# A conv block in fp32 on eight cores: the two rows of the h=1 gate go between the first three taps

## The chip, the cores and the metric

One Trainium2 chip, all 8 NeuronCores. Each core runs the same program on its own eighth of the input; there is no exchange between cores. The time is the device time in microseconds of the slowest core, median of several runs. 522.55 us is the median before, from 3 runs (522.0 to 523.71).

## What is computed

```python
def _L0_conv_ref(x, g_norm, w_in, b_in, w_dw, b_dw, w_out, b_out):
    y = _rmsnorm2d(x, g_norm)                          # over the 128 channels
    ab = einsum('oc,bcft->boft', w_in, y) + b_in       # 128 -> 512
    a, b = (ab[:, :H], ab[:, H:])                      # H = 256
    y = a * sigmoid(b)
    y = conv(y, w_dw, 3x3, padding=[(1, 1), (2, 0)], feature_group_count=H) + b_dw
    y = silu(y)
    out = einsum('co,boft->bcft', w_out, y) + b_out    # 256 -> 128
    return x + out
```

x is (4, 128, 128, 512) in fp32: batch, channels, rows F, tokens T. Each core takes one batch item and half of its rows (64 and one more for the conv's edge).

## The kernel before

Channels lie on the 128 partitions. The work goes in pairs of rows (`ROWS = 2`, 128x1024 elements): 33 fronts (normalise, project, gate) and 32 pairs of the conv and the output projection. The 256 gated channels are two halves: h=0 goes through the depthwise conv on TensorE (block matrices, line 881, after DMAs have laid y0 out anew), h=1 through the conv on VectorE, as 9 taps. Every fp32 product on TensorE is three matmuls of high and low parts, `three_pass`, line 799 for the in-projection into p_b (the sigmoid's argument) and p_a, lines 903 and 917 for the out-projection of h=1 and h=0 into p_o. GpSimd makes the low parts, ScalarE the high parts, tanh, silu and some squares.

What the h=1 half does on VectorE:

- `gate1(m)`, line 707: for each of the two rows of front m, (p_a + bias) * sig into a row of y1, 128x512 each. y1 has six row slots. It waits for TensorE's a_ready and ScalarE's sig_ready. Its y1_ready is waited for by TensorE (`project_a(m + 1, 0)`, which overwrites p_a, needs both rows) and by ScalarE (the tanh of the next front's h=1, which overwrites sig).
- `first_tap(m)` on ScalarE, line 499: the first of the 9 products of pair m, y1 * weight into p_tap, two rows of PSUM. It waits for tap_done of all eight taps of the pair before, since there is one p_tap.
- `tap(m, i)`, i = 0 to 7, line 725: p_tap + y1 * weight back into p_tap, 128x1024; the last one (i = 7) writes z1 in SBUF instead. Each waits for the one before, tap 0 for first_tap. When the rows that it reads wrap round y1's six slots (`tap_runs`), which befalls the kh=1 products of every third pair, that is first_tap and taps 0 and 1, it is two instructions of 128x512.
- `gate0(m)`, line 692: the same as gate1 for h=0, one instruction of 128x1024.
- `add_residual(m, r)`, line 738: p_o + bias + x for a row of the output, 128x512, which TensorE's next row of the out-projection (`project_s1`, one p_o) and the store on SyncE's queue wait for.

Each engine's order is written out by hand, as a loop over steps s = 1 to 32. In step s VectorE does front s's gate1, the eight taps of pair s-2, gate0 of front s+1 and the two residual rows of pairs s-5:

```python
for s in range(1, FRONTS):
    if s >= 2:
        gate1(s)
    tap(s - 2, 0)
    tap(s - 2, 1)
    add_residual(s - 5, 0)
    tap(s - 2, 2)
```

then taps 3 and 4, gate0(s + 1), tap 5, add_residual(s - 5, 1), taps 6 and 7. TensorE's step is: z0 row 1, conv, project_a(s, 1), project_b, sum_squares, project_s1(s - 5, 0), project_b, conv, z0 row 0, project_b, project_a(s + 1, 0), project_s1(s - 5, 1), project_b. ScalarE's: square, high parts, silu_block, half_up(s, 1), tanh, mean_squares, first_tap(s - 2), tanh, silu_taps(s - 3), silu_block, high parts, tanh, half_up, tanh.

The taps of pair s-2 read rows of y1 that gate1 wrote in step s-1 at the latest; gate1(s) writes slots that pair s-3's taps read last.

Of the kernel before, what the change touches and what calls it, by code (L numbers as in the profile page):

```python
# [24 lines left out]
def conv_block(nc, x, g_norm, w_in_t, b_in, w_dw, w_blk, b_dw, b_blk, w_out_t, b_out, out):  # L25
# [16 lines left out]
    def valid(index, count):  # L42
        return 0 <= index < count

    def halves_of(m):

        return [r for r in range(ROWS) if ROWS * m - 1 + r >= 0]

    def unit(m, h):

        return HB * m + h
# [3 lines left out]
    def rows_to(m):  # L55

        return ROWS * m + 1
# [20 lines left out]
    def out_bank(n):  # L78
        return (p_b if n > TWO_OUT and n % 2 else p_o)[:, :]

    def tap_runs(m, kh):

        at = [(ROWS * m + r + kh) % Y1_ROWS for r in range(ROWS)]
        return [(0, at[0], 2)] if at[1] == at[0] + 1 else [(0, at[0], 1), (1, at[1], 1)]

    def x_slot(row):
        return (row + 1) % X_ROWS

    ctx = ExitStack()
    with ctx:  # L90
# [506 lines left out]
        def _(dve):  # L597
# [29 lines left out]
            def build_blocks(dp):  # L627

                dve.wait_ge(zeroed, TILES * POS + 1)
                dve.wait_ge(weights_loaded, 16 * LOADS)  # L630
                places = G * 2 * QUAD * POS
                nc.vector.tensor_tensor(raw_block(dp).rearrange("p (w c) -> p w c", c=Q),
                                        eye[:, :].unsqueeze(1).to_broadcast([128, places, Q]),
                                        wblk[:, dp, :].unsqueeze(2).to_broadcast([128, places, Q]), ALU.mult
                                        ).then_inc(built, 1)
# [47 lines left out]
            def gate0(m):  # L683

                if not valid(m, FRONTS):
                    return
                first = halves_of(m)[0]
                dve.wait_ge(a_ready, unit(m, 0) + 1)
                dve.wait_ge(sig_ready, unit(m, 0) + 1)
                if m >= 2:  # L690
                    dve.wait_ge(y_moved, Y_MOVES * (m - 1))
                nc.vector.scalar_tensor_tensor(out=y0[:, m % 2, first:, :, :].rearrange("p r t j -> p (r t j)"),  # L692
                                               in0=p_a[:, first:, :].rearrange("p r t -> p (r t)"),
                                               scalar=bin_sb[:, 0:1],
                                               in1=sig[:, 0, first:, :].rearrange("p r t -> p (r t)"),
                                               op0=ALU.add, op1=ALU.mult).then_inc(y0_ready, 1)

            def gate1(m):

                if not valid(m, FRONTS):  # L700
                    return
                dve.wait_ge(a_ready, unit(m, 1) + 1)
                dve.wait_ge(sig_ready, unit(m, 1) + 1)
                for r in halves_of(m):
                    y = y1[:, (ROWS * m + r) % Y1_ROWS, PAD:TP].rearrange("p (j t) -> p t j", t=PH)
                    a, s = (v.rearrange("p (t j) -> p t j", t=PH) for v in (p_a[:, r, :], sig[:, 1, r, :]))
                    nc.vector.scalar_tensor_tensor(out=y, in0=a, scalar=bin_sb[:, 1:2], in1=s,  # L707
                                                   op0=ALU.add, op1=ALU.mult).then_inc(y1_ready, 1)

            def tap(m, i):  # L710
                if not valid(m, PAIRS):
                    return
                kh, kw = TAPS[i]
                if i == 0:
                    dve.wait_ge(first_done, m + 1)
                    dve.wait_ge(y1_ready, rows_to(m + 1))
                if m or i:
                    dve.wait_ge(tap_done, len(TAPS) * m + i)
                after = p_tap
                if i == len(TAPS) - 1:  # L720
                    after = z1
                    if m >= 1:
                        dve.wait_ge(z1_ready, m)
                for r, at, n in tap_runs(m, kh):
                    last = nc.vector.scalar_tensor_tensor(  # L725
                        out=after[:, r:r + n, :], in0=y1[:, at:at + n, kw:kw + T],
                        scalar=wdw[:, kh * KW + kw:kh * KW + kw + 1], in1=p_tap[:, r:r + n, :],
                        op0=ALU.mult, op1=ALU.add)
                last.then_inc(tap_done, 1)

            def add_residual(m, r):

                if not valid(m, PAIRS):
                    return
                n = ROWS * m + r
                dve.wait_ge(p_o_ready, n + 1)
                row = xr[:, x_slot(n), :]
                nc.vector.scalar_tensor_tensor(out=row, in0=out_bank(n), scalar=bout_sb[:, 0:1], in1=row,  # L738
                                               op0=ALU.add, op1=ALU.add).then_inc(o_ready, 1)
# [13 lines left out]
            xn_low(1)  # L753
            build_blocks(1)
            gate1(0)
            normalise(2)
            gate0(1)
            prepare_wout()
            xn_low(2)
            gate1(1)  # L760
            mean_squares(4)
            build_blocks(2)
            for s in range(1, FRONTS):
                if s >= 2:
                    gate1(s)
                tap(s - 2, 0)
                tap(s - 2, 1)
                add_residual(s - 5, 0)
                tap(s - 2, 2)
                tap(s - 2, 3)  # L770
                tap(s - 2, 4)
                gate0(s + 1)
                tap(s - 2, 5)
                add_residual(s - 5, 1)
                tap(s - 2, 6)
                tap(s - 2, 7)
# [239 lines left out]
```

## Time and profile before

| | us |
|---|---|
| median of 3 runs | 522.55 |
| the profiled execution, its time | 523.83 |
| its span, slowest core (core 2) | 522.0 |
| spans of all cores | 516.8 to 522.0 |
| busy on that core: PE / DVE / ACT / POOL | 483.2 / 470.0 / 441.4 / 421.9 |
| weight loads (PEld, beside PE) | 363.6 |
| chain that ended last: PE / DVE / issue / ACT | 73% / 11% / 3% / 3% |
| the taps, line 725 (p_tap) | 244 instructions, 290.5 busy |
| granted TensorE clock, slowest core | 0.98 |

Busy times are sums over the whole span; PE and DVE overlap. In the profile PE is TensorE, DVE VectorE, ACT ScalarE, POOL GpSimd, SP SyncE. The chain that ended last is followed back from the last instruction, at each step to what released it, or to the instruction ahead of it on its engine.

### The profile page before, as it was taken

To read this page: it belongs to the slowest core of one execution; us is meant where nothing else is said; L and a number is where in the kernel's file an instruction comes from. 1 tells how busy PE (TensorE), PEld (TensorE's weight loads), DVE (VectorE), ACT (ScalarE), POOL (GpSimd) and SP (SyncE) were. 2 spreads that over 40 slices of the span, in tenths; PEclk is the share of its full clock that TensorE was granted. 3 is DMA by queue.
4 is the path that set the end of the run, shared out by engine and by line. 5 is a ranking of instruction groups with operands and counts; after the bars stand their busy time and mean duration, and the time that the engine had idled before them with its cause. 6 is when DMAs were issued, how large, how long until landed. Compare 5 with 4: busy or idle time off the path is not lost.

```text
span 522.0 us, 10494 instructions; the slowest of 8 cores (516.8 to 522.0 us)
## 1 busy us (share of the span) xinstructions
PE 483.2 (93%) x3738; PEld 363.6 (70%) x3738; DVE 470.0 (90%) x467; ACT 441.4 (85%) x590; POOL 421.9 (81%) x207
## 2 busy tenths in 40 slices
PE   2965888999999999999999999999999999999766
PEld 2433566777777777777777777778777777777642
DVE  3483799999999999999999999999999999999883
ACT  2466789999999999999999999999999999887530
POOL 2357966999999999999998999999999999875530
PEclk9996999999999999999999999999999999999997
DMA  6153346666767787677777667757786676654445
GB/s 179 40 142 96 99 132 164 161 178 194 194 165 189 169 195 185 183 198 188 175 196 193 187 171 193 189 154 191 195 202 179 183 194 155 158 126 109 108 66 183
DMA packets 67823, 85.61 MB, mean 164 GB/s; under 512 B 17724, under 2 KB 51260, under 8 KB 67772
## 3 DMA queue, kind: packets, MB, share of 16 engines
q1 hardware_dynamic: 67772, 84.94, 62.0%
q8 instruction: 30, 0.49, 0.4%
q14 instruction: 21, 0.17, 0.1%
HBM read 33.80 MB, written 16.90 MB: 97 GB/s over the span
## 4 chain that ended last, share of the span: by engine, by line
PE 73%; DVE 11%; issue 3%; ACT 3%; SPq 1%; POOL 0%; DMA 0%; POOLq 0%; ACTq 0%; DVEq 0%
PE p_c L881 23%; PE p_b L799 15%; PE p_a L799 15%; PE p_o L917 7%; PE p_o L903 7%; DVE p_tap L725 7%; PE p_c L812 3%; DVE y L692 1%; SPq L268 1%; DVE z L725 1%; ACT sig L450 1%; DVE xr L738 1%; PE p_o L912 1%; DVE y L707 1%; PE p_b L900 0%
## 5 line engine op out<-in xcount | busy, mean ns | idle before, releaser
L725 DVE SCALAR_TENSOR_TENSOR p_tap<-y,wdw,p_tap 128x1024 f32<-128x1024 f32 (+1 forms) x244 | 290.5, 1198 | 6.5 <-ACT p_tap L499 1.8
L881 PE MATMUL p_c<-yb_hi,block_lo 64*128 64x256 f32 x744 | 112.1, 295 | 0.9 <-issue 0.9
L881 PE MATMUL p_c<-yb_lo,block_hi 64*128 64x256 f32 x744 | 105.9, 278 | 0.0
L881 PE MATMUL p_c<-yb_hi,block_hi 64*128 64x256 f32 x744 | 105.8, 278 | 0.0
L450 ACT ACTIVATE sig<-p_b,bin_half 128x512 f32<-128x512 f32 x130 | 88.9, 684 | 19.2 <-PE p_b L799 15.6
L372 POOL TENSOR_TENSOR yb_lo<-yb,yb_hi 128x1024 fp32r<-128x1024 f32 x33 | 73.4, 2223 | 23.6 <-ACT yb_hi L466 23.5
L380 POOL TENSOR_TENSOR s_lo<-s,s_hi 128x1024 fp32r<-128x1024 f32 x30 | 72.5, 2418 | 22.7 <-ACT s_hi L519 22.7
L881 PEld LDWEIGHTS p_c<-yb_hi,block_lo 64*128 64x128 f32 x744 | 71.2, 185 | 23.9 <-issue 22.7
L357 POOL TENSOR_TENSOR xn<-xr,rinv_b 128x1024 f32<-128x1024 f32 x30 | 72.4, 2412 | 10.6 <-DMA rinv_b<-rinv_dram 9.1
L458 ACT ACTIVATE sig<-sig,half 128x1024 f32<-128x1024 f32 (+1 forms) x66 | 75.3, 1140 | 0.1
L364 POOL TENSOR_TENSOR xn_lo<-xn,xn_hi 128x1024 fp32r<-128x1024 f32 x30 | 72.4, 2413 | 1.6 <-ACT xn_hi L440 1.6
L388 POOL TENSOR_TENSOR z_lo<-z,z_hi 128x1024 fp32r<-128x1024 f32 x30 | 72.2, 2408 | 0.1
L881 PEld LDWEIGHTS p_c<-yb_hi,block_hi 64*128 64x128 f32 x744 | 71.3, 186 | 0.0
L881 PEld LDWEIGHTS p_c<-yb_lo,block_hi 64*128 64x128 f32 x744 | 71.3, 185 | 0.0
L349 POOL TENSOR_TENSOR rinv<-ms_sb,neg_half 128x8 f32<-128x8 f32 (+1 forms) x33 | 54.6, 1656 | 20.5 <-DMA ms_sb<-ms_row 10.9
L799 PE MATMUL p_b<-xn_hi,win_lo 128*128 128x512 f32 x130 | 56.0, 431 | 14.7 <-ACT sig L450 13.2
L488 ACT ACTIVATE zb<-p_c,bblk 128x256 f32<-128x256 f32 x124 | 51.7, 470 | 9.2 <-PE p_c L881 8.2
L799 PE MATMUL p_a<-xn_hi,win_lo 128*128 128x512 f32 x130 | 55.7, 429 | 1.1 <-DVE y L692 1.1
L738 DVE SCALAR_TENSOR_TENSOR xr<-p_o,bout_sb,xr 128x512 f32<-128x512 f32 x60 | 44.8, 747 | 8.8 <-PE p_o L917 6.3
L799 PE MATMUL p_b<-xn_lo,win_hi 128*128 128x512 f32 x130 | 52.3, 403 | 0.0
L799 PE MATMUL p_a<-xn_lo,win_hi 128*128 128x512 f32 x130 | 52.2, 402 | 0.0
L799 PE MATMUL p_b<-xn_hi,win_hi 128*128 128x512 f32 x130 | 52.2, 402 | 0.0
(108 smaller groups left out, 920.7 us busy)
## 6 DMA issues: line engine op xcount, KB each, us to landing
yb<-y SPq DMA_DIRECT2D x132, 128.0 KB, 4.3
xr<-x SPq DMA_DIRECT2D x32, 512.0 KB, 5.1
z<-zb SPq DMA_DIRECT2D x256, 64.0 KB, 2.5
out<-xr SPq DMA_DIRECT2D x64, 256.0 KB, 3.2
rinv_b<-rinv_dram SPq DMA_DIRECT2D x31, 512.0 KB, 5.1
ms_sb<-ms_row SPq DMA_DIRECT2D x31, 4.0 KB
rinv_dram<-rinv SPq DMA_DIRECT2D x31, 4.0 KB, 1.9
xr<-x SPq DMA_DIRECT2D x1, 256.0 KB, 3.2
```

The source lines that it names most:

```text
L349: nc.gpsimd.tensor_tensor(rinv[:, m % 2, begin:], ms_sb[:, m % 2, begin:], neg_half[:, begin:], ALU.pow).then_inc(rinv_ready, 1)
L357: nc.gpsimd.tensor_tensor(xn[:, :], front(m), rinv_b[:, :], ALU.mult).then_inc(xn_ready, 1)
L364: nc.gpsimd.tensor_tensor(xn_lo[:, m % 2, :], xn[:, :], xn_hi[:, m % 2, :].bitcast(fp32), ALU.subtract).then_inc(xn_lo_ready, 1)
L372: nc.gpsimd.tensor_tensor(yb_lo[:, s, :, 1:1 + TB], yb[:, :, :], yb_hi[:, s, :, 1:1 + TB].bitcast(fp32), ALU.subtract).then_inc(yb_lo_read ...
L380: nc.gpsimd.tensor_tensor(s1_lo[:, m % 2, :, :, :], s1[:, m % 2, :, :, :], s1_hi[:, m % 2, :, :, :].bitcast(fp32), ALU.subtract).then_inc( ...
L388: nc.gpsimd.tensor_tensor(z0_lo[:, :, :], z0[:, m % 2, :, :], z0_hi[:, :, :].bitcast(fp32), ALU.subtract).then_inc(z0_lo_ready, 1)
L450: nc.scalar.activation(sig[:, h, r, :], p_b[:, :], ACT.Tanh, bias=bin_half[:, HB + h:HB + h + 1], scale=0.5).then_inc(tanh_ready, 1)
L458: nc.scalar.activation(s, s, ACT.Identity, bias=half[:, 0:1], scale=0.5).then_inc(sig_ready, 1)
L488: nc.scalar.activation(zb[:, 2 * g // G, t, g % (G // 2), :], conv_bank(u, t), ACT.Silu, bias=bblk[:, t * G + g:t * G + g + 1]).then_inc(z ...
L725: last = nc.vector.scalar_tensor_tensor(out=after[:, r:r + n, :], in0=y1[:, at:at + n, kw:kw + T], scalar=wdw[:, kh * KW + kw:kh * KW + kw ...
L799: ins = nc.tensor.matmul(psum, w, v, start=i == 0, stop=i == len(todo) - 1)
L881: last = nc.tensor.matmul(conv_bank(u, t), w[rows, g, dp, dj, :], v[rows, (QUAD * k + dp) % BLOCK_SLOTS, g, dj:dj + TB], start=i == 0, sto ...
```

## The change

In `gate1` an argument says which of the two rows to do, and in the loop over steps the two calls stand behind tap 0 and behind tap 1; the first residual row moves from behind tap 1 to behind tap 2.

```diff
-            def gate1(m):
+            def gate1(m, rows=(0, 1)):
...
                 for r in halves_of(m):
+                    if r not in rows:
+                        continue
...
             for s in range(1, FRONTS):
+                tap(s - 2, 0)
                 if s >= 2:
-                    gate1(s)
-                tap(s - 2, 0)
+                    gate1(s, (0,))
                 tap(s - 2, 1)
+                if s >= 2:
+                    gate1(s, (1,))
+                tap(s - 2, 2)
                 add_residual(s - 5, 0)
-                tap(s - 2, 2)
                 tap(s - 2, 3)
                 tap(s - 2, 4)
                 gate0(s + 1)
```

VectorE's instructions of a step with whole taps, before. `z<-y` is the eighth tap of the pair before, `y<-p_a` of 128x2x256 a row of gate1, `y<-p_a` of 128x1024 gate0, `xr<-p_o` a residual row:

```order
L725 SCALAR_TENSOR_TENSOR z<-y,wdw,p_tap 128x1024
L707 SCALAR_TENSOR_TENSOR y<-p_a,bin_sb,sig 128x2x256 x2
L725 SCALAR_TENSOR_TENSOR p_tap<-y,wdw,p_tap 128x1024 x2
L738 SCALAR_TENSOR_TENSOR xr<-p_o,bout_sb,xr 128x512
L725 SCALAR_TENSOR_TENSOR p_tap<-y,wdw,p_tap 128x1024 x3
L692 SCALAR_TENSOR_TENSOR y<-p_a,bin_sb,sig 128x1024
```

The same place with the change:

```order
L727 SCALAR_TENSOR_TENSOR z<-y,wdw,p_tap 128x1024
L727 SCALAR_TENSOR_TENSOR p_tap<-y,wdw,p_tap 128x1024
L709 SCALAR_TENSOR_TENSOR y<-p_a,bin_sb,sig 128x2x256
L727 SCALAR_TENSOR_TENSOR p_tap<-y,wdw,p_tap 128x1024
L709 SCALAR_TENSOR_TENSOR y<-p_a,bin_sb,sig 128x2x256
L727 SCALAR_TENSOR_TENSOR p_tap<-y,wdw,p_tap 128x1024
L740 SCALAR_TENSOR_TENSOR xr<-p_o,bout_sb,xr 128x512
L727 SCALAR_TENSOR_TENSOR p_tap<-y,wdw,p_tap 128x1024 x2
L692 SCALAR_TENSOR_TENSOR y<-p_a,bin_sb,sig 128x1024
```

Both gate rows stood between the eighth tap and the next first tap; now the first tap follows the eighth directly, a gate row is behind each of the first two taps, and the residual row is behind the third.

VectorE at step 2, the first with taps, where there are no residual rows yet; before:

```order
L692 SCALAR_TENSOR_TENSOR y<-p_a,bin_sb,sig 128x1024
L707 SCALAR_TENSOR_TENSOR y<-p_a,bin_sb,sig 128x2x256 x2
L725 SCALAR_TENSOR_TENSOR p_tap<-y,wdw,p_tap 128x1024 x5
L692 SCALAR_TENSOR_TENSOR y<-p_a,bin_sb,sig 128x1024
L725 SCALAR_TENSOR_TENSOR p_tap<-y,wdw,p_tap 128x1024 x2
```

With the change:

```order
L692 SCALAR_TENSOR_TENSOR y<-p_a,bin_sb,sig 128x1024
L727 SCALAR_TENSOR_TENSOR p_tap<-y,wdw,p_tap 128x1024
L709 SCALAR_TENSOR_TENSOR y<-p_a,bin_sb,sig 128x2x256
L727 SCALAR_TENSOR_TENSOR p_tap<-y,wdw,p_tap 128x1024
L709 SCALAR_TENSOR_TENSOR y<-p_a,bin_sb,sig 128x2x256
L727 SCALAR_TENSOR_TENSOR p_tap<-y,wdw,p_tap 128x1024 x3
L692 SCALAR_TENSOR_TENSOR y<-p_a,bin_sb,sig 128x1024
```

The first tap of all comes ahead of the gate rows, and the second row of gate1 comes two taps later than it did. SyncE's and ScalarE's orders are the same as before.

## Rows read from the trace of the kernel before

**Rows 1.** Busy us of each engine in 240 to 300 us.
```profile
core 2: us, PE busy (x) PEld busy (x) DVE busy (x) ACT busy (x) POOL busy (x), PEclk, DMA share, GB/s
240.00:300.00 60.00, 60.00 (x502) 46.68 (x499) 58.43 (x59) 57.29 (x79) 55.77 (x26) 1.00 0.71 186
```

**Rows 2.** Chain of waits: start us, us, what; two steps.
```profile
272.13 1.40 PE p_a L799 x6
273.53 0.70 PE p_o L903 x3
...
287.80 0.70 PE p_o L903 x3
```

**Rows 3.** Timeline, VectorE, one whole step: start us, us, instruction, [idle before <-releaser].
```profile
266.12 1.28 DVE L725 SCALAR_TENSOR_TENSOR z<-y,wdw,p_tap 128x1024 f32<-128x1024 f32 x1
267.32 1.41 DVE L707 SCALAR_TENSOR_TENSOR y<-p_a,bin_sb,sig 128x512 f32<-128x512 f32 x2
268.65 2.62 DVE L725 SCALAR_TENSOR_TENSOR p_tap<-y,wdw,p_tap 128x1024 f32<-128x1024 f32 x2
271.48 0.75 DVE L738 SCALAR_TENSOR_TENSOR xr<-p_o,bout_sb,xr 128x512 f32<-128x512 f32 x1 [0.21 <-PE p_o L917]
272.14 3.93 DVE L725 SCALAR_TENSOR_TENSOR p_tap<-y,wdw,p_tap 128x1024 f32<-128x1024 f32 x3
275.98 1.28 DVE L692 SCALAR_TENSOR_TENSOR y<-p_a,bin_sb,sig 128x1024 f32<-128x1024 f32 x1
277.18 1.28 DVE L725 SCALAR_TENSOR_TENSOR p_tap<-y,wdw,p_tap 128x1024 f32<-128x1024 f32 x1
278.37 0.74 DVE L738 SCALAR_TENSOR_TENSOR xr<-p_o,bout_sb,xr 128x512 f32<-128x512 f32 x1
279.03 1.28 DVE L725 SCALAR_TENSOR_TENSOR p_tap<-y,wdw,p_tap 128x1024 f32<-128x1024 f32 x1
280.35 1.28 DVE L725 SCALAR_TENSOR_TENSOR z<-y,wdw,p_tap 128x1024 f32<-128x1024 f32 x1
```

**Rows 4.** Timeline, ScalarE, the same step: its product into p_tap.
```profile
267.50 1.12 ACT L499 ACTIVATE p_tap<-y,wdw 128x1024 f32<-128x1024 f32 x1 [0.36 <-DVE z L725]
```

**Rows 5.** Timeline, VectorE, a step whose rows wrap.
```profile
294.61 1.28 DVE L725 SCALAR_TENSOR_TENSOR z<-y,wdw,p_tap 128x1024 f32<-128x1024 f32 x1
...
297.32 2.86 DVE L725 SCALAR_TENSOR_TENSOR p_tap<-y,wdw,p_tap 128x512 f32<-128x512 f32 x4
300.09 0.75 DVE L738 SCALAR_TENSOR_TENSOR xr<-p_o,bout_sb,xr 128x512 f32<-128x512 f32 x1
```

**Rows 6.** Timelines: VectorE's gate and TensorE behind it; TensorE after a wait; running.
```profile
52.36 1.28 DVE L692 SCALAR_TENSOR_TENSOR y<-p_a,bin_sb,sig 128x1024 f32<-128x1024 f32 x1 [8.52 <-PE p_a L799]
53.79 0.71 PE L799 MATMUL p_a<-xn_hi,win_lo 128*128 128x512 f32 x1 [0.19 <-DVE y L692]
...
82.12 0.47 PE L799 MATMUL p_b<-xn_hi,win_lo 128*128 128x512 f32 x1 [0.30 <-ACT sig L450]
...
259.04 0.39 PE L903 MATMUL p_o<-s_hi,wout_lo 128*128 128x512 f32 x1
```

**Rows 7.** Timelines, VectorE and ScalarE: gate1 of step 2; first taps of steps 3, 4, 5, 32.
```profile
56.42 1.41 DVE L707 SCALAR_TENSOR_TENSOR y<-p_a,bin_sb,sig 128x512 f32<-128x512 f32 x2 [2.77 <-ACT sig L458]
69.44 1.12 ACT L499 ACTIVATE p_tap<-y,wdw 128x1024 f32<-128x1024 f32 x1 [0.29 <-DVE z L725]
70.59 6.59 DVE L725 SCALAR_TENSOR_TENSOR p_tap<-y,wdw,p_tap 128x1024 f32<-128x1024 f32 x5
83.64 6.84 DVE L725 SCALAR_TENSOR_TENSOR p_tap<-y,wdw,p_tap 128x512 f32<-128x512 f32 x7
97.16 2.61 DVE L725 SCALAR_TENSOR_TENSOR p_tap<-y,wdw,p_tap 128x1024 f32<-128x1024 f32 x2 [0.34 <-ACT p_tap L499]
...
482.49 2.62 DVE L725 SCALAR_TENSOR_TENSOR p_tap<-y,wdw,p_tap 128x1024 f32<-128x1024 f32 x2
```

**Rows 8.** Timeline, SyncE's queue: the stores of the step.
```profile
274.74 0.91 SPq L276 DMA_DIRECT2D out<-xr  x2
```

## Prediction

> **What bounds the kernel now.** I read the views from coarse to fine. The busy times in a stretch [rows 1] show TensorE at 60.00 of 60 us at full granted clock, VectorE at 58.43, ScalarE at 57.29. The chain of waits [rows 2] says which of the first two decides: it runs through TensorE piece after piece, and the same piece, the h=1 half of the out-projection, comes at 273.53 and again at 287.80. A step is thus 14.27 us. The whole stretch says the same: the first tap of step 5 starts at 97.16, that of step 32 at 482.49 [rows 7], so 27 steps took 385.33 us, 14.27 each. TensorE is the bound, but by little, so the next question is how long VectorE would take alone.
>
> VectorE's own timeline gives it [rows 3]. All distances are from start to start. A tap followed by a tap, which needs the sum before it in p_tap, takes 1.32 (279.03 to 280.35). A tap followed by something that doesn't need it takes 1.20 (275.98 follows 3.84 after three taps began: 1.32 + 1.32 + 1.20; and 277.18 to 278.37 is 1.19). A residual row and the tap behind it take 0.66 (278.37 to 279.03), two gate rows 1.33 (267.32 to 268.65), 0.67 each. From the first tap (268.65) to the eighth (280.35) are 11.70; of these the residual row at 271.48 came 0.31 late for TensorE (1.32 + 1.20 after 268.65 would have been 271.17), so the body is 11.39 of VectorE's own. From the eighth tap to the next first tap are 2.53 (266.12 to 268.65). Together 13.92: VectorE has 0.35 to spare in a step.
>
> What stands in these 2.53 is the heart of the case. The next pair's first product is ScalarE's: it overwrites p_tap, so it waits for the eighth tap. The eighth tap starts at 266.12, ScalarE starts at 267.50, marked as waiting for it, and takes 1.12, to 268.62 [rows 4]; VectorE's first tap starts at 268.65. Between them VectorE does the two gate rows, 267.32 to 268.65. **They end just when the hand-over ends.** They cost nothing today, since VectorE could do nothing else.
>
> **The change, part by part.** It adds and removes no instruction; ScalarE's, TensorE's and SyncE's order stay, and so do GpSimd's instructions. It moves 2 rows in each of 31 steps.
>
> (a) *The cover of the hand-over goes.* VectorE still needs 2.53 from the eighth tap to the next first tap, 1.38 + 1.12 + 0.03, since the moved rows are behind that tap now. It now idles there from 1.28 on. In one step of three the rows of y1 wrap round its six slots; ScalarE's product is then two instructions, and the hand-over is 294.61 to 297.32, 2.71 [rows 5].
>
> (b) *The rows enter the body.* First tap to second: 1.20 + 0.67 in place of 1.32, +0.55. Second to third: 1.20 + 0.67 in place of 1.20 + 0.66 with the residual row, +0.01. Third to fourth, where the residual row now is: 1.86 in place of 1.32, +0.54. Sum +1.10: that is 1.33 for two rows less two dependent pairs broken up, 0.12 each. Body 11.39 + 1.10 = 12.49.
>
> (c) *VectorE's round.* 2.53 + 12.49 = 15.02 in a plain step. In a wrapped one 0.18 more for the hand-over and 0.24 more for taps one and two in four halves (297.32 to 300.09 is 2.77 [rows 5], against 2.53 without a wait), 15.44. Mean (2 x 15.02 + 15.44)/3 = 15.16. That is above TensorE's 14.27, so VectorE becomes the bound and TensorE gets the waits.
>
> (d) *A second round through three engines.* The residual row of r=0 now ends 2.53 + 1.87 + 1.87 + 1.20 + 0.75 = 8.22 after the eighth tap starts, in place of 271.48 + 0.75 - 266.12 = 6.11. TensorE's second half of the out-projection waits for it; it began at 273.53 in the chain [rows 2], 7.4 after. So TensorE will wait there, and then everything behind it: one piece of this kind starts at 259.04 [rows 6], and ScalarE was ready for its first product 0.36 before 267.50 [rows 4], at 267.14 or, as its instructions overlap by 0.1, 267.05: 8.05 later. From VectorE to a waiting TensorE I take 0.15 (52.36 + 1.28 to 53.79), and 0.08 for the restart, the 0.47 of a first matmul behind a wait at full clock against 0.39 of a running one (all [rows 6]). Round: 0.15 + 0.08 + 8.05 + 1.15 (product and handing on) + 4.94 + 0.75 = 15.12, as good as VectorE's 15.02. The longer decides: 15.1 plain, 0.42 more wrapped, mean 15.24. I take this one, and keep 15.16 as the lower end. Over 27 steps: 27 x (15.24 - 14.27) = **+26.2**, lower end 27 x 0.89 = +24.0.
>
> (e) *The later gate rows.* The second ends 2.53 + 1.87 + 1.20 + 0.75 = 6.35 after the eighth tap starts. TensorE's p_a piece that waits for it began at 272.13 in the chain [rows 2], 6.0 after. So it waits to 6.5 and, at 1.40 long, ends at 7.9, still ahead of 8.37, where (d) holds the next piece anyway. Cost nothing, covered by (d); if that cover went it would be 0.5 a step, still under VectorE's own round. On SyncE's queue the store of that residual row was issued at 274.74 [rows 8], 8.62 after the eighth tap started; the row ends at 8.22 now, so what is queued behind the store (the spread of rinv, the moves of y0) isn't held. No DMA is moved; rows were never in a wait's way there.
>
> (f) *The first steps.* In step 2 VectorE idled 2.77 before the gate rows at 56.42, for ScalarE [rows 7]; a tap fills that now. Little comes of it: ScalarE waited only 0.29 for its next product [rows 7], held until then by its own work, so -0.3. Steps 3 and 4 have no residual rows, so there both gate rows break dependent pairs, +1.10 each in the body. First tap to first tap was 83.64 - 70.59 = 13.05 and 97.16 - 83.64 = 13.52 [rows 7], the second with 0.34 of waiting for ScalarE in it, which the longer body takes up. Sum -0.3 + 1.10 + 0.76 = **+1.5**, rounded.
>
> (g) *The end.* The body of step 32 has the rows in it too, **+1.1**. From its eighth tap on nothing is moved, and the stretch behind it starts with ScalarE's product and VectorE's eight last taps, which all shift. I give nothing back there, 1 us at most.
>
> Sum 26.2 + 1.5 + 1.1 = +28.8 with the longer round, 24.0 + 2.6 = +26.6 with VectorE's alone. The profiled execution has a span of 522.0 and took 523.83, 1.3 above the median of 522.55; a shift of so many waits applies to either. 522.55 + 28.8 = 551.4 and 522.55 + 26.6 = 549.2; as the two rounds are equal within what I can read, I take the middle, **550.3**.
>
> **A rule against the change.** That a tap and what stands behind it are 1.20 apart when independent, 1.32 when dependent, is in [rows 3]. The Trainium skill, "VectorE: DVE Perf Modes", section "The DRAIN you can't avoid", says that each VectorE instruction is followed by a flush of the pipeline whether or not a semaphore stands between. By that rule alone, separating dependent taps would win nothing, and the 0.24 of (b) would be lost. The trace disagrees, with 0.12 a pair.
>
> **The rivals.**
> *The spaced taps win nothing* (4 in 100). The place is the distance from tap to gate row: if a gate row that reads p_a can't start until the tap is through, 1.32 in place of 1.20, two places in each of 30 steps cost 30 x 0.24 = 7.2, so 557.5. Against it: gate0 reads p_a too, and starts 1.20 behind its tap. The rule above would give this time.
> *TensorE's two waits in a step add up* (10 in 100). If the p_a piece's wait of (e) doesn't end inside (d)'s, because the gate of h=0 or ScalarE's tanh behind it is late in turn, 0.2 to 0.5 a step come on top, 5 to 13 us: 555 to 563, say 558. For it: both rounds of (c) and (d) are already equal, so any delay on one shows. Against: gate0 is due at 2.53 + 8.12 = 10.65, nearly 3 us after its p_a.
> *Part of the hand-over finds cover* (8 in 100). If ScalarE's product is sooner done than in these rows, or TensorE's slack pays back in the first and last steps, half to nine tenths of the step's loss of 0.93 may be left: 27 x 0.46 + 2.6 = 15.0 to 27 x 0.84 + 2.6 = 25.3, so 537.6 to 547.9, say 541. Against it: the product's 1.12 has no spare in it.
> *Faster* (2 in 100): TensorE stays the bound. Place: the hand-over; price: nothing, because a step of VectorE stays within 14.27. It decides at a hand-over of 14.27 - 12.49 = 1.78 us. Then only the first steps' -0.3, at best the 1.5 by which step 2's taps come sooner, is left: 521.0 to 522.3. Against it: 1.12 of the 2.53 is the product's own time, 1.28 the tap's, and neither is touched.
> *No change* (2 in 100): the same with a step at 14.3, 522 to 524. That the change doesn't do what it says is excluded by the order of instructions.
>
> **The numbers.** The forecast has 74 in 100, between 545 and 555. The range reaches to part of the sums that add up and part of the found cover: 543 to 557. A measurement of this kernel can tell about 0.3%, 1.6 us. Faster by more 0.02, within 0.02, slower 0.96.
>
> **What would show it.** In the changed profile: VectorE idle about 1.2 to 1.4 before each first tap, released by ScalarE's product, some 36 to 40 us in all; eighth tap to first tap 2.53 to 2.7; tap to gate row 1.20; body 12.5; a step of 15.1 to 15.5; TensorE waiting for the residual row ahead of the h=1 out-projection, about 0.9 a step, and VectorE's busy time as before. ScalarE's wait for the eighth tap should shrink to near nothing if the second round binds, and stay at 0.2 or so if VectorE's does. Wrong would be: no idle before the first tap, a step at 14.3, or a third wait in the chain.

## The result, and the profile after

The changed kernel takes 549.88 us, median of 4 runs (549.25 to 550.42), against 522.27 us (4 runs) of the kernel before beside it: ratio 1.0524, 95% interval 1.0499 to 1.0550, slower. Forecast was 550.3. The two profiled executions took 549.25 and 523.83 us; the spans of their slowest cores are 547.5 (core 5 after) and 522.0 (core 2 before), and these two cores are compared here. So 25.4 to 25.5 us are to be found in them. That is less than the 27.6 of the medians, since the changed kernel's profile is of its shortest execution, and the one before is of an execution 1.6 over its median; the means of the eight cores' spans, 546.4 and 519.9, are 26.4 apart.

Busy time of the engines in the same stretch as [rows 1], with the same columns:

```profile
core 5: us, PE busy (x) PEld busy (x) DVE busy (x) ACT busy (x) POOL busy (x), PEclk, DMA share, GB/s
240.00:300.00 60.00, 58.48 (x465) 43.79 (x464) 54.54 (x55) 54.21 (x74) 52.88 (x25) 1.00 0.67 176
```

No engine is full any more. TensorE falls from 60.00 to 58.48, and VectorE from 58.43 to 54.54. VectorE now sets the pace although it is less busy: its round has a wait in it. The granted clock of this stretch is 1.00, as it was before, so nothing of its loss is the clock's.

VectorE's timeline of one plain step, beside [rows 3]:

```profile
277.30 1.28 DVE L727 SCALAR_TENSOR_TENSOR z<-y,wdw,p_tap 128x1024 f32<-128x1024 f32 x1
279.82 1.29 DVE L727 SCALAR_TENSOR_TENSOR p_tap<-y,wdw,p_tap 128x1024 f32<-128x1024 f32 x1 [1.25 <-ACT p_tap L499]
281.02 0.75 DVE L709 SCALAR_TENSOR_TENSOR y<-p_a,bin_sb,sig 128x512 f32<-128x512 f32 x1
281.68 1.28 DVE L727 SCALAR_TENSOR_TENSOR p_tap<-y,wdw,p_tap 128x1024 f32<-128x1024 f32 x1
282.87 0.75 DVE L709 SCALAR_TENSOR_TENSOR y<-p_a,bin_sb,sig 128x512 f32<-128x512 f32 x1
283.53 1.28 DVE L727 SCALAR_TENSOR_TENSOR p_tap<-y,wdw,p_tap 128x1024 f32<-128x1024 f32 x1
284.72 0.75 DVE L740 SCALAR_TENSOR_TENSOR xr<-p_o,bout_sb,xr 128x512 f32<-128x512 f32 x1
285.38 2.61 DVE L727 SCALAR_TENSOR_TENSOR p_tap<-y,wdw,p_tap 128x1024 f32<-128x1024 f32 x2
287.90 1.28 DVE L692 SCALAR_TENSOR_TENSOR y<-p_a,bin_sb,sig 128x1024 f32<-128x1024 f32 x1
...
292.26 1.28 DVE L727 SCALAR_TENSOR_TENSOR z<-y,wdw,p_tap 128x1024 f32<-128x1024 f32 x1
```

The hand-over of p_tap, eighth tap to first tap, is 279.82 - 277.30 = 2.52, the 2.53 of before; but half of it, 1.25, is now idle time, marked as waiting for ScalarE's product. The body, 279.82 to 292.26, is 12.44, where it was 11.39 without its wait. Step: 14.96, against 14.27.

ScalarE at that hand-over, beside [rows 4]:

```profile
278.28 0.47 ACT L474 ACTIVATE ms_row<-p_c,eps 128x256 f32<-128x256 f32 x1
278.67 1.12 ACT L499 ACTIVATE p_tap<-y,wdw 128x1024 f32<-128x1024 f32 x1
```

ScalarE no longer waits for the eighth tap: its product starts at 278.67, 0.09 after the tap's end (277.30 + 1.28 = 278.58) and right behind its own short copy. The waits of the whole middle, 100 to 480 us, say the same for all steps (us in total, times, longest):

```profile
DVE p_tap L727 <- ACT p_tap L499: 32.9, 25, 1.5
...
PE p_o L907 <- DVE xr L740: 5.3, 25, 0.2
PE p_a L803 <- DVE y L709: 4.3, 9, 0.6
...
ACT p_tap L499 <- DVE z L727: 0.3, 1, 0.3
```

VectorE waits in every step, 1.3 us; TensorE waits for the residual row in every step, 0.2, and for the second gate row in nine, 0.5 each; ScalarE waited for the eighth tap once. The chain of waits (start, us, what), beside [rows 2], shows the round through three engines (left out: TensorE's work from 286.55 to 292.59, without a gap):

```profile
284.81 0.67 DVE xr L740
285.48 0.14 issue
285.61 0.93 PE p_o L907 x3
...
292.59 0.61 PE p_c L816 x8
293.20 0.02 issue
293.22 0.36 ACT ms_row L474
293.59 0.05 issue
293.63 1.13 ACT p_tap L499
```

Residual row, 0.14 to TensorE, its work to the sums of squares, ScalarE's short copy, the product, and then VectorE's first taps again up to the next residual row.

The first tap of step 5, of step 32, and the last residual row, beside [rows 7]:

```profile
98.56 1.29 DVE L727 SCALAR_TENSOR_TENSOR p_tap<-y,wdw,p_tap 128x1024 f32<-128x1024 f32 x1 [1.93 <-ACT p_tap L499]
...
506.70 1.29 DVE L727 SCALAR_TENSOR_TENSOR p_tap<-y,wdw,p_tap 128x1024 f32<-128x1024 f32 x1 [1.25 <-ACT p_tap L499]
...
544.18 0.75 DVE L740 SCALAR_TENSOR_TENSOR xr<-p_b,bout_sb,xr 128x512 f32<-128x512 f32 x1 [0.97 <-PE p_b L916]
```

In the kernel before these stood at 97.16, 482.49 and 518.77. So 1.40 us came before step 5, 24.21 - 1.40 = 22.81 in the 27 steps to step 32 (408.14 / 27 = 15.12 each, + 0.85), and 25.41 - 24.21 = 1.20 behind.

The other cores confirm the middle and correct the ends. From the first tap of step 5 to that of step 32 every core takes 408.1 to 408.2 us, where they took 385.1 to 385.6 before. In the mean of the eight cores the first tap of step 5 comes 1.5 later, the middle is 22.8 longer, and from the first tap of step 32 to the last residual row it is 37.6 in place of 35.4 us, so 2.2 more, not 1.20: core 2 before had one of the longest ends, 36.3.

### The profile page after: what moved, and what is told of

It is laid out like the page before. It is cut to its first block, busy times and chain, and to the rows that moved or that the text cites. A ratio compares the mean times of both kernels' runs of the same rounds, so it can differ in the third digit from the quotient of the medians.

```text
span 547.5 us, 10525 instructions; the slowest of 8 cores (544.2 to 547.5 us)
## 1 busy us (share of the span) xinstructions
PE 494.1 (90%) x3738; PEld 362.4 (66%) x3738; DVE 463.5 (85%) x467; ACT 441.6 (81%) x590; POOL 420.8 (77%) x207
## 4 chain that ended last, share of the span: by engine, by line
PE 40%; DVE 29%; issue 12%; ACT 9%; SPq 1%; POOLq 0%; POOL 0%; DMA 0%; ACTq 0%
DVE p_tap L727 19%; PE p_c L885 11%; PE p_a L803 9%; PE p_b L803 8%; ACT p_tap L499 6%; DVE y L709 4%; PE p_o L907 4%; DVE xr L740 4%; PE p_o L921 3%; PE p_c L816 3%; ACT ms_row L474 2%; DVE z L727 1%; DVE y L692 1%; SPq L268 1%; PE p_o L916 1%
## 5 line engine op out<-in xcount | busy, mean ns | idle before, releaser
L727 DVE SCALAR_TENSOR_TENSOR p_tap<-y,wdw,p_tap 128x1024 f32<-128x1024 f32 (+1 forms) x244 | 289.7, 1195 | 44.2 <-ACT p_tap L499 42.8
L803 PE MATMUL p_a<-xn_hi,win_lo 128*128 128x512 f32 x130 | 57.4, 441 | 11.3 <-DVE y L709 8.5
L803 PE MATMUL p_b<-xn_hi,win_lo 128*128 128x512 f32 x130 | 54.7, 421 | 12.3 <-ACT sig L450 10.8
L803 PE MATMUL p_a<-xn_hi,win_hi 128*128 128x512 f32 x130 | 51.7, 398 | 0.0
```

Of the source, the lines that this page charges most:

```text
L727: last = nc.vector.scalar_tensor_tensor(out=after[:, r:r + n, :], in0=y1[:, at:at + n, kw:kw + T], scalar=wdw[:, kh * KW + kw:kh * KW + kw ...
L803: ins = nc.tensor.matmul(psum, w, v, start=i == 0, stop=i == len(todo) - 1)
```

## The experiments

Diffs are to the changed kernel. Ratios are to the kernel before on the same chip (522.71 and 522.73 us).

**e1, one row ahead.** Half of the cover is put back: one gate row stands ahead of the first tap, the other behind it, and the residual row is where it was before the change.

```diff
+                if s >= 2:
+                    gate1(s, (0,))
                 tap(s - 2, 0)
-                if s >= 2:
-                    gate1(s, (0,))
-                tap(s - 2, 1)
                 if s >= 2:
                     gate1(s, (1,))
+                tap(s - 2, 1)
+                add_residual(s - 5, 0)
                 tap(s - 2, 2)
-                add_residual(s - 5, 0)
                 tap(s - 2, 3)
```

> Row 0 of the gate stays ahead of the first tap, row 1 goes behind it; the residual row stays behind the second tap as before. Theory A (the hand-over of p_tap between the eighth tap, ScalarE's product and the first tap lost its cover): the hand-over is half covered, VectorE's round is 2.53 + 11.39 + 0.54 = 14.46 in a plain step, 14.88 in a wrapped one, 14.60 in the mean against TensorE's 14.27, so 27 x 0.33 + 1 = +10: 532 us, and VectorE idles 0.6 before a first tap. Theory B (the loss is the late residual row of r=0, which holds TensorE): the row ends only 0.5 later than before, TensorE's slack takes that, 522 to 524.

Measured: 532.87 us, ratio 1.0196 (1.0178 to 1.0214). VectorE's timeline of e1, eighth tap to eighth tap:

```profile
285.44 1.28 DVE L727 SCALAR_TENSOR_TENSOR z<-y,wdw,p_tap 128x1024 f32<-128x1024 f32 x1
286.64 0.75 DVE L709 SCALAR_TENSOR_TENSOR y<-p_a,bin_sb,sig 128x512 f32<-128x512 f32 x1
287.97 1.29 DVE L727 SCALAR_TENSOR_TENSOR p_tap<-y,wdw,p_tap 128x1024 f32<-128x1024 f32 x1 [0.59 <-ACT p_tap L499]
...
299.88 1.28 DVE L727 SCALAR_TENSOR_TENSOR z<-y,wdw,p_tap 128x1024 f32<-128x1024 f32 x1
```

The hand-over is 2.53 again, with one gate row and 0.59 of idle time in it, and the step is 14.44, forecast 14.46. Theory B, at most 524, is 9 us off.

**e2, both rows behind the first tap**, with the residual row where it was.

```diff
                 tap(s - 2, 0)
                 if s >= 2:
-                    gate1(s, (0,))
+                    gate1(s)
                 tap(s - 2, 1)
-                if s >= 2:
-                    gate1(s, (1,))
+                add_residual(s - 5, 0)
                 tap(s - 2, 2)
-                add_residual(s - 5, 0)
                 tap(s - 2, 3)
```

> Both gate rows stand behind the first tap, the residual row behind the second as in the kernel before. It ends 1.2 us earlier in the step than in the changed kernel. Theory A (hand-over without cover sets VectorE's own round): one dependent pair less is broken up, so the round is 0.12 longer than the changed kernel's 14.96, 30 x 0.12 = 3.6 more: 553 us, TensorE no longer waits for the residual row. Theory B (the round through residual row, TensorE and ScalarE is what costs): that round falls by 1.2 to 13.8, TensorE is the bound again, 522 to 526.

Measured: 551.74 us, ratio 1.0562 (1.0546 to 1.0579), 1.9 us over the changed kernel, not 3.6. The 3.6 are there in the middle: the first tap at 281.16 and the next at 296.26 make a plain step of 15.10, 0.14 over the changed kernel's, and from step 5 to step 32 every core takes 411.7 to 411.8 us, 3.6 more. In the mean of the cores 0.4 is won back ahead of step 5 and 1.0 behind the first tap of step 32. Waits of e2 in 100 to 480 us:

```profile
DVE p_tap L727 <- ACT p_tap L499: 33.0, 25, 1.5
...
ACT p_tap L499 <- DVE z L727: 22.3, 25, 1.3
```

ScalarE now waits for the eighth tap in each of 25 steps, 0.9 us: the round through TensorE and ScalarE has that much room, and the step is no shorter for it. So VectorE's own round is enough to explain the loss; theory B, which gave 522 to 526, falls here. One part of theory A missed: TensorE still waits for the residual row, 0.25 us in each of 24 steps (6.1 in all). It doesn't reach VectorE, since ScalarE behind it is ready 0.9 before the eighth tap ends.

**e3, the residual row alone.** Both gate rows stand ahead of the first tap.

```diff
+                if s >= 2:
+                    gate1(s)
                 tap(s - 2, 0)
-                if s >= 2:
-                    gate1(s, (0,))
                 tap(s - 2, 1)
-                if s >= 2:
-                    gate1(s, (1,))
                 tap(s - 2, 2)
                 add_residual(s - 5, 0)
```

> Both gate rows stay ahead of the first tap, only the first residual row goes from behind the second tap to behind the third. Theory A: the hand-over is covered, VectorE's round stays 13.9, the row ends 7.1 after the eighth tap starts, just ahead of TensorE's use at 7.4, no change: 522 to 523.5. Theory B: a later residual row is what costs; with 1 us of the 2.1 us of lateness some 10 us of the 27.6 should appear, 530 or more.

Measured: 523.52 us, ratio 1.0016 (1.0006 to 1.0025). Not the 530 of theory B. The interval leaves out 1, so some 0.8 us are real. They are not in the steps: from step 5 to step 32 e3's cores take 384.6 to 384.9 us, 0.65 less than before in the mean, although some first taps wait 0.3 to 0.5 for ScalarE. They are behind step 32, where from its first tap to the last residual row e3 needs 36.5 us in the mean of the cores and the kernel before 35.4.

**e4, the second gate row behind the third tap**, the residual row behind the second: the two are exchanged.

```diff
                 tap(s - 2, 1)
-                if s >= 2:
-                    gate1(s, (1,))
-                tap(s - 2, 2)
                 add_residual(s - 5, 0)
+                tap(s - 2, 2)
+                if s >= 2:
+                    gate1(s, (1,))
                 tap(s - 2, 3)
```

> As the changed kernel, but the residual row stands behind the second tap and the second gate row behind the third. VectorE's own round is unchanged, 14.96 plain. Theory C (the prediction's reading that a late gate row is hidden only while its p_a piece ends before the residual row's wait): the second row now ends 8.16 after the eighth tap starts, p_a starts at 8.3, the out-projection behind it at 9.8, ScalarE's product 8.0 later at 17.8, so the round is 17.8 - 1.4 = 16.4, 1.5 over the changed kernel: 27 x 1.5 = 40 more, 589 us. Theory D (VectorE's own round alone sets the step): 550 us.

Measured: 605.36 us, ratio 1.1585 (1.1567 to 1.1604), 55 us over the changed kernel where theory C gave 39. Theory D is out. Two things were not as theory C had them. First the round: in e4's chain of waits it does not go through ScalarE's product in a plain step, but from the second gate row to TensorE, through 13.8 us of TensorE's order (p_a, out-projection, both convs) to the residual row of the next step, then a tap, then the gate row:

```profile
313.56 0.14 issue
313.70 1.64 PE p_a L803 x6
...
326.55 0.90 PE p_o L921 x3
327.45 0.03 issue
327.48 0.04 DVE xr L740
...
328.15 1.28 DVE p_tap L727
329.43 0.67 DVE y L709
330.09 0.14 issue
330.23 1.64 PE p_a L803 x6
```

From p_a to p_a are 16.53; theory C had 16.4, by another path. Second, TensorE's clock. In some steps p_a is what this row of the chain shows:

```profile
346.98 2.88 PE p_a L803 x6
349.86 1.01 PE p_o L907 x3
```

2.88 in place of 1.64, 1.01 in place of 0.70: 1.55 more. TensorE's clock fell, as the section on the hardware shows. From first tap to first tap, nine of the 27 steps between 100.72 and 562.04 take 18.0 to 18.3 us, the others 16.2 to 16.8. Nine times 1.55 are 14.0 of the 461.3 - 408.1 = 53.2 us that this stretch is longer than in the changed kernel, and the 39.2 left are what theory C gave.

**e5 and e6, half of ScalarE's product.** In the changed kernel (e5) and in the kernel before (e6), `first_tap` makes the product for the pair's first row alone. Both leave out the second row's first product of the conv. e6's edit is to the kernel before.

```diff
-                for r, at, n in tap_runs(m, kh):
+                for r, at, n in [(0, tap_runs(m, kh)[0][1], 1)]:
```

> The changed kernel with ScalarE's first product made for the first row of the pair alone, 128x512 (the second row's first product is left out of the conv). Theory A: the product is on the path, 0.69 in place of 1.12 plain and 1.30 wrapped, so the hand-over is 2.1 everywhere, 0.43 to 0.61 less a step, 30 x 0.49 = 14.7 less than 549.9: 535 us. Theory E (VectorE's lost time is the waits of the gate rows or of TensorE, the product is beside the path): 549 to 550.

> The kernel before with the same half product (the second row's first product is left out of the conv). Theory A: the hand-over is covered by the two gate rows and TensorE is the bound at 14.27, so nothing changes: 521 to 523. If ScalarE's work or the hand-over set the step already, up to 10 us less.

Measured: e5 535.3 us, ratio 1.0232 (1.0210 to 1.0254), 14.6 less than the changed kernel, where 14.7 was forecast. e6 522.5 us, ratio 0.9999 (0.9990 to 1.0009). In e5 the eighth tap at 285.24 is followed by

```profile
287.34 1.29 DVE L727 SCALAR_TENSOR_TENSOR p_tap<-y,wdw,p_tap 128x1024 f32<-128x1024 f32 x1 [0.82 <-ACT p_tap L499]
```

after 2.10, and a step is 299.78 - 285.24 = 14.54. The same cut in ScalarE's work is worth 14.6 us behind one order of VectorE and nothing behind the other: the product is on the path only where the gate rows don't cover it.

**e7, the change in step 2 alone.** Every other step has the order of before.

```diff
+                if s != 2:
+                    gate1(s) if s >= 2 else None
                 tap(s - 2, 0)
-                if s >= 2:
+                if s == 2:
                     gate1(s, (0,))
                 tap(s - 2, 1)
-                if s >= 2:
+                if s == 2:
                     gate1(s, (1,))
+                add_residual(s - 5, 0)
                 tap(s - 2, 2)
-                add_residual(s - 5, 0)
```

> The change in step 2 alone, where VectorE idled 2.77 us ahead of the gate rows; every later step as before. The prediction's estimate is 0.3 less: 522.0, not to be told from no change. If step 2's 1.5 us on VectorE passed on to the end: 520.8.

Measured: 522.7 us, ratio 1.0003 (0.9994 to 1.0013). VectorE's timeline of e7:

```profile
53.80 1.28 DVE L727 SCALAR_TENSOR_TENSOR p_tap<-y,wdw,p_tap 128x1024 f32<-128x1024 f32 x1
56.08 0.76 DVE L709 SCALAR_TENSOR_TENSOR y<-p_a,bin_sb,sig 128x512 f32<-128x512 f32 x1 [1.00 <-ACT sig L458]
...
70.19 6.59 DVE L727 SCALAR_TENSOR_TENSOR p_tap<-y,wdw,p_tap 128x1024 f32<-128x1024 f32 x5 [1.01 <-ACT p_tap L499]
...
97.13 2.61 DVE L727 SCALAR_TENSOR_TENSOR p_tap<-y,wdw,p_tap 128x1024 f32<-128x1024 f32 x2 [0.35 <-ACT p_tap L499]
```

The tap does run in the idle time, and 1.00 of the wait of 2.77 is left. But the first tap of step 3 starts at 70.19 in place of 70.59, and that of step 5 at 97.13 in place of 97.16. What VectorE wins there it waits off: 1.01 us before step 3's first tap, where it did not wait before.

**e8, one row ahead and the hand-over in halves.** e1's order; the eighth tap is two instructions of one row each, with a semaphore of its own for the first, and ScalarE's product starts row by row. Left out of the diff are e1's lines and the semaphore's declaration.

```diff
+                        act.wait_ge(*((tap_done, len(TAPS) * m) if r else (row_done, m)))
...
+                if i == len(TAPS) - 1:
+                    runs = [(r, (ROWS * m + r + kh) % Y1_ROWS, 1) for r in range(ROWS)]
...
+                    if i == len(TAPS) - 1 and r == 0:
+                        last.then_inc(row_done, 1)
```

> The order of e1 (one gate row ahead of the first tap, one behind), and the hand-over in halves: the eighth tap is two instructions of 128x512, and ScalarE's product for a row starts when that row of the eighth tap is done. Theory A: ScalarE's second half starts 1.5 after the eighth tap does and ends at 2.2, so the hand-over is 2.2 in place of 2.53 plain and 2.71 wrapped; VectorE's round is 14.60 - 0.37 = 14.2, just under TensorE's 14.27: 522 to 525 us. If the cost is in the order itself and not in the hand-over: like e1.

Measured: 522.55 us, ratio 1.0001 (0.9990 to 1.0012): all of e1's 10 us are gone with the order unchanged. The hand-over of a wrapped step is 295.38 - 292.93 = 2.45 in e8, not 2.2: ScalarE's product started at 294.05, behind its own copy of 293.68, though the first half of the tap was done at 293.7. In steps without that delay it is 2.18. Where TensorE is the bound there is room for that: it was busy 299.30 of the 300 us from 180 to 480, so there was nothing more to win.

No order tried beats the kernel before; e7 and e8 equal it.

## Why the prediction was right, and which of its terms were off

*What bounded the kernel* was TensorE, by 0.35 us a step over VectorE. e6 (shorter product, no gain) and e8 (VectorE's round forecast at 14.2, same time) bear it out.

*(a), the cover.* 2.52 and 2.71 (309.93 - 307.22 in a wrapped step) for the hand-over, forecast 2.53 and 2.71. VectorE waits for the product 42.8 us in all, forecast 36 to 40. Of the surplus 1.9 is in steps 3 and 5, where the first taps waited 2.53 and 1.93, and 1.25 is the last pair's wait (at 520.60), which stood in the kernel before too. e1 and e5 price the hand-over from both sides: cover half of it and 17 of 27.6 us come back, shorten it by 0.49 a step and 14.6 do.

*(b), the body.* 12.44, forecast 12.49: tap and independent instruction were 1.19 apart, gate row and tap 0.66, each 0.01 under what I took. The rival by which spacing wins nothing falls, with its price of 7.2 us: a gate row starts 1.19 to 1.20 behind its tap, 0.09 before the tap ends, and dependent taps are 1.31 to 1.32 apart. And e2, with one pair less spaced, has a step 0.14 longer. The prediction had put this rival beside the Trainium skill, "VectorE: DVE Perf Modes", section "The DRAIN you can't avoid", and said that the trace disagrees. It disagrees only with the one rule that the prediction took from there. The same section of the Trainium skill adds that a next instruction that is not held starts earlier, and with that the trace agrees.

*(c) and (d), the two rounds*, were forecast equal, 15.02 and 15.12; the step came to 14.96, and in the changed kernel ScalarE is free just when the eighth tap ends, which is what a tie looks like. The prediction said that ScalarE's missing wait would speak for (d) as the bound. By that sign (d) binds, but e2 corrects it: with (d) eased by 0.9 us a step the time doesn't fall. (c) alone sets the same pace. The 27 steps gave 22.8 us, forecast 24.0 to 26.2: this term was mis-sized, by 0.05 us in VectorE's step and 0.15 in the second round. There the prediction put 8.05 through TensorE and ScalarE, though its rows give 267.05 - 259.04 = 8.01, and 0.08 on top for the restart; measured were 8.02 with the restart in it (285.61 to 293.63).

*(e), the late gate row:* p_a started 6.46 after the eighth tap (283.76 - 277.30), forecast 6.5, and the out-projection behind it at 8.31, forecast 8.37. It cost nothing, as forecast, because the residual row came later still. e4 shows what stood behind that sentence: exchange the two and the same lateness costs 55 us. What missed is the size of TensorE's waits. They were put at 0.9 a step for the residual row, more than the 0.69 by which a plain step grew, and were 0.2 (5.3 us in 25 steps), with 0.5 more for the gate row in nine steps.

*(f) and (g), the ends:* 1.40 forecast 1.5, and 1.05 in the body of step 32 (518.07 - 492.81 = 25.26, less 24.21) forecast 1.1. Inside (f) two errors cancelled: step 3 began 0.97 earlier in the trace, 0.3 forecast, and the hand-over from step 4 to step 5 waited 1.93 for ScalarE, so that step 4 grew by 1.32 (98.56 - 83.72 = 14.84 against 13.52), forecast 0.76. Of the 0.97, 0.29 stood there before any moved instruction (gate0 at 52.07 against 52.36), and in e7, with the same step 2, it was 0.40. Behind the eighth tap of step 32 (g) gave nothing. In the mean of the cores that stretch is 1.1 longer. It is so in e3 too and not in e2, which speaks for the residual row's later place, but e4 has it without that move: the cause stays open.

The sum in the two traces is 25.4 us, in the mean of the cores 26.4, against 27.7 forecast; the medians of the runs moved by 27.6. The mechanism was right; that the predicted time is within half a microsecond of the measured one is in part luck, as a middle that was put 1.2 to 3.4 us too high made up for an end put too low.

*The rivals.* "TensorE's waits add up": they didn't, one is inside the other. "Part of the hand-over finds cover": none did. "Faster" needed a hand-over of 1.78; it was 2.52.

## What to carry to other kernels

An instruction that takes time beside a wait costs nothing; moved elsewhere, it costs its whole length and uncovers the wait. So before moving work on an engine that has little room, measure from start to start what the instruction ahead hands to another engine and gets back, and look whether what stands between is exactly what fills it. Spacing dependent instructions won 0.24 us a step here, and the cover that it was paid with was 1.33.
Where the hand-over itself is too long, cutting it by rows, so that the other engine starts on the first half, restores a freedom of order (e8).
Then follow the moved results to the engines that wait for them: TensorE's own order, VectorE's round and the round through three engines were 14.27, 14.96 and 14.96 us here, and an exchange of two neighbours made a fourth of 16.5 that ruled.

## What the runs showed of the hardware

In e4's middle TensorE's granted clock is 1.00 but for a few us in ten of the 27 steps from 100.72 to 562.04; nine of these grew by it, the last hardly. One matmul each behind TensorE's wait for the gate row, in four steps of e4:

```profile
278.92 0.77 PE L803 MATMUL p_a<-xn_hi,win_lo 128*128 128x512 f32 x1 [2.09 <-DVE y L709]
...
297.10 0.47 PE L803 MATMUL p_a<-xn_hi,win_lo 128*128 128x512 f32 x1 [2.33 <-DVE y L709]
...
313.70 0.47 PE L803 MATMUL p_a<-xn_hi,win_lo 128*128 128x512 f32 x1 [2.10 <-DVE y L709]
...
346.98 0.75 PE L803 MATMUL p_a<-xn_hi,win_lo 128*128 128x512 f32 x1 [2.28 <-DVE y L709]
```

And the stretches around the last, on core 5, with the columns of [rows 1]:

```profile
345.00:348.00 3.00, 1.02 (x3) 0.87 (x4) 3.00 (x3) 1.94 (x3) 3.00 (x2) 0.83 0.62 95
348.00:351.00 3.00, 3.00 (x10) 2.40 (x9) 2.42 (x3) 0.65 (x1) 1.54 (x1) 0.60 0.54 185
351.00:354.00 3.00, 3.00 (x36) 2.50 (x36) 3.00 (x4) 2.40 (x3) 0.00 (x0) 1.00 0.49 147
```

Behind the waits of 297.10 and 313.70 the engine went on at its upper level, 2.4 GHz: p_a took 1.64 in the second case. Behind those of 278.92 and 346.98 it went on at the lower, 1.2 GHz, with matmuls 0.43 apart in place of 0.23 (346.98 to 350.1 in the last case), and was back at the upper by 350.5. At 106.73 five matmuls ran at the upper level behind a wait of 2.10, and it fell with the sixth.

So a wait's price on TensorE is not only its length: the fall added 1.55 us. It is the largest error in the expectations, 14 of e4's 55 us. The length of that wait doesn't tell the cases apart: 2.09 was followed by the lower level and 2.10 was not, 2.28 was and 2.33 was not. The order of work ahead is the same in each step. What decides stays open. In the changed kernel, where TensorE's waits for VectorE in the middle are 0.6 at most, the granted clock from 100 to 480 us is 1.00.
